# A selective-scan block taken batch by batch, with half of its input projection and half of its output product moved into the scan

## The edit

- Only the u half of the projection stands in front, batch 0 before batch 1, in 16 tiles of 512 tokens, each with its own convolution and SiLU. The weights of w_in are loaded in two halves.
- The root mean squares, the splits and the rows of C of batch 0 are put between the u tiles of batch 1. The rows of C are kept for one batch at a time and copied by ScalarE alone; those of batch 1 follow at the end of the first batch's scan.
- The scan goes through all 128 units of batch 0 and then those of batch 1. The root mean squares and the split of batch 1 stand in the first units of batch 0's scan.
- The gate half (64 products in 16 tiles, each with a SiLU and a reload of the table for the exponentials) is placed between units 6 and 112 of batch 0's scan.
- The output product of batch 0's 4 token tiles (32 products) is placed in batch 1's scan; the other 4 tiles stay behind the scan.
- The spread rows of B have two PSUM banks in place of three. The softplus has one buffer in place of two.

```diff
+GATE_FROM, GATE_TO = 6, 112
+GATE_AT = [GATE_FROM + q * (GATE_TO - GATE_FROM) // (NK * 4) for q in range(NK * 4)]
+CROW_AT = {n: BU - NS + 3 + n for n in range(NS)}
+WO_AT = [BU + 12 + 28 * (q // DC) + 3 * (q % DC) for q in range(TS_ * DC)]
...
+            def to_u(j, part):
+
+                b, c = divmod(j, DC)
+                if j >= 2 and part == 0:
+                    pe.wait_ge(conv_done, j - 1)
+                for e in range(2 * part, 2 * part + 2):
+                    mm = T.matmul(bank(j % 2), WU[:, e, c * P:c * P + P], XNT[:, e, b * S:b * S + S],
+                                  start=(e == 0), stop=(e == EC - 1))
+                if part:
+                    mm.then_inc(u_ps, 1)
...
+            for j in range(NK):
+                to_u(j, 0)
+                if j >= NK - 3:
+                    c_rows(0, 4 * (j - NK + 3))
+                    c_rows(0, 4 * (j - NK + 3) + 1)
+                to_u(j, 1)
+                if j >= NK - 3:
+                    c_rows(0, 4 * (j - NK + 3) + 2)
+                    c_rows(0, 4 * (j - NK + 3) + 3)
+                if j:
+                    to_ssm(j - 1)
+                if j == DC + 1:
+                    mean_square(0)
+                if j == DC + 4:
+                    delta_in(0)
...
             for m in range(UNITS + 4):
                 if m < UNITS:
                     b_rows(m)
                 if m >= 4:
                     sum_states(m - 4)
...
+                for q in range(NK * EC):
+                    if m == GATE_AT[q]:
+                        to_gate(q // EC, q % EC)
...
+                for q in range(TS_ * DC):
+                    if m == WO_AT[q]:
...
+                        out_scan(q // DC, q % DC, bank(5))
-            for i in range(NT):
-                if i >= 2:
+            for i in range(TS_, NT):
+                if i >= TS_ + 2:
                     pe.wait_ge(x_scan, i - 1)
```

On ScalarE, in the front and in the scan:

```diff
+            def silu_gate(q):
+
+                c, b = divmod(q, NB)
+                act.wait_ge(g_ps, q + 1)
+                if b and c >= 2:
+                    act.wait_ge(bs_done, NB)
+                A.activation(GS[:, b, c, :], bank(5), ACT.Silu).then_inc(gs_done, 1)
...
+            for j in range(NK):
+                silu_u(j)
+                if j == DC:
+                    squares(0)
+                if j == DC + 2:
+                    root(0)
+                if j == NK - 3:
+                    A.preload_act_table_set("natural_log_exp_and_others")
+                    for part in range(3):
+                        softplus(0, part)
+                if j >= NK - 3:
+                    for n in range(4 * (j - NK + 3), 4 * (j - NK + 3) + 4):
+                        c_row(0, n)
...
+                if m == 3:
+                    A.preload_act_table_set("natural_log")
+                    root(1)
+                    A.preload_act_table_set("natural_log_exp_and_others")
...
+                for q in range(NK):
+                    if m == GATE_AT[4 * q + 3] + 1:
+                        silu_gate(q)
+                        A.preload_act_table_set("natural_log_exp_and_others")
+                for r in range(NS):
+                    if m == CROW_AT[r] + 1:
+                        c_row(1, r)
```

On VectorE, in the scan:

```diff
+                if m == 6:
+                    scaled_rows(1)
+                if m >= 8 and m % 2 == 0 and (m - 8) // 2 < 12:
+                    split(1, (m - 8) // 2)
+                for i in range(TS_):
+                    if m == WO_AT[DC * i + DC - 1] + 4:
+                        add_scan(i, bank(5))
```

More of the change, by code:

```diff
@@ new lines, in build @@
+        YT = at(o, S); o += S
+        assert o <= 39440
+        D = at(39460, 2 * S).rearrange("p (k t) -> p k t", k=2)
+        SPL = at(39460 + 2 * S, S)
+        WG = at(41000, EC * DI).rearrange("p (c n) -> p c n", c=EC)
+        WO = at(41000, DC * E).rearrange("p (c n) -> p c n", c=DC)
+        DU = at(45096, 2 * S).rearrange("p (k t) -> p k t", k=2)
+        WU = at(46504, EC * DI).rearrange("p (c n) -> p c n", c=EC)
+        GN = 5
+        G = at(46504, GN * S).rearrange("p (k t) -> p k t", k=GN)
@@ new lines, in build @@
+        PN = [GS[0:SP_, 1, DC - 1, :], at(46504 + GN * S, S, SP_)]
+        BS = [at16(46120, S, SP_), at16(52480, S, SP_)]
+        CS = at16(52736, S, SP_)
+        WX = at(50600, DC * SP_).rearrange("p (c n) -> p c n", c=DC)
+        AC = at(51240, P)
+        CP = at(51368, DC * 7).rearrange("p (c n) -> p c n", n=7)
+        LW = at(51424, 1, SP_)
+        WD = at(51425, DI, RK)
+        PICK = at16(small + 144, NS * P, SP_).rearrange("p (n m) -> p n m", n=NS)
+        SS, SQ, RMS, RES2 = (GS[0:SP_, 1, c, :] for c in range(3, 7))
@@ L292, in build @@
+        WB = at16(R0 + 8192 + (DC + 2) * S, 2 * S, SP_).rearrange("p (k t) -> p k t", k=2)
         o = R0 + 16384
@@ L731, in _, with convolve @@
             dve.wait_ge(ld_scan, 16 * 5)
[L732 to L737, removed]
+            def convolve(j):
+                b, c = divmod(j, DC)
+                dve.wait_ge(u_ps, j + 1)
+                if j >= 2:
+                    dve.wait_ge(u_done, j - 1)
+                ps, cv = bank(j % 2), CV[:, j % 2, :]
                 own.step(V.tensor_scalar(cv, ps, CP[:, c, KC - 1:KC], CP[:, c, KC:KC + 1], ALU.mult, ALU.add))
@@ L746, in _ @@
                         ins.then_inc(conv_done, 1)
[L747 to L767, removed]
+            def scaled_rows(b):
+                dve.wait_ge(rr_done, b + 1)
+                dve.wait_ge(ss_ev, b + 1)
+                V.scalar_tensor_tensor(PN[b], SS, LW[:, 0:1], RMS, ALU.mult, ALU.mult).then_inc(pn_done, 1)
@@ new lines, in split @@
+            def split(b, part):
+                dst, a, done = ((CS, 64, cs_done), (BS[b], RK, bs_done))[part // 6]
+                src, hi, mid, res = (t[a:a + NS] for t in (PN[b], WB[:, 0], WB[:, 1], RES2))
+                if part % 6 == 0:
+                    if part == 0:
+                        dve.wait_ge(pick_done, 1)
+                        dve.wait_ge(pn_done, b + 1)
+                        dve.wait_ge(sq_done, b + 1)
+                        if b:
+                            dve.wait_ge(c_ps, NS)
+                    own.step(V.tensor_copy(hi, src))
+                elif part % 6 == 1:
+                    own.wait()
+                    own.step(V.tensor_tensor(res, src, hi, ALU.subtract))
+                elif part % 6 == 2:
+                    own.wait()
+                    own.step(V.tensor_copy(mid, res))
+                elif part % 6 == 3:
+                    own.wait()
+                    own.step(V.tensor_copy(dst[0:NS], hi))
+                elif part % 6 == 4:
+                    own.step(V.tensor_copy(dst[32:32 + NS], mid))
+                else:
+                    own.wait()
+                    V.tensor_tensor(dst[64:64 + NS], res, mid, ALU.subtract).then_inc(done, 1)
@@ L798, in gate, with add_scan @@
                     dve.wait_ge(y_done, k)
[L799 to L806, removed]
+                V.scalar_tensor_tensor(YT, U[:, b, c, :], CP[:, c, 6:7], bank(6 + k % 2), ALU.mult, ALU.add)\
+                 .then_inc(y_read, 1)
+            def add_scan(i, ps):
+                dve.wait_ge(wo_ps, i + 1)
+                V.tensor_tensor(X[:, i, :], X[:, i, :], ps, ALU.add).then_inc(x_scan, 1)
+            dve.wait_ge(ln_tr, 3 * NT)
+            own.step(V.memset(CS, 0.0))
+            own.step(V.memset(BS[0], 0.0))
+            own.step(V.memset(BS[1], 0.0))
+            own.wait()
+            V.tensor_copy(PICK, const("pick", SP_).unsqueeze(2).broadcast_to([SP_, NS, P])).then_inc(pick_done, 1)
+            for j in range(NK):
+                convolve(j)
+                if j == DC + 3:
+                    scaled_rows(0)
+                    for part in range(6):
+                        split(0, part)
+                if j == DC + 4:
+                    for part in range(6, 12):
+                        split(0, part)
+                if j == NK - 2:
                     delta(0)
-            dve.wait_ge(c_ev_act, NS // 2)
             times_b(0)
@@ L1146, in _ @@
             evac_ln(2)
[L1147 to L1152, removed]
-            A.activation(SQ, bank(4, 2)[0:SP_], ACT.Square).then_inc(sq_done, 1)
-            A.activation(SS, bank(4, 2)[0:SP_], ACT.Copy).then_inc(ss_ev, 1)
@@ L1155, in _, with silu_u, squares @@
-            act.wait_ge(ms_ps, 1)
-            own.step(A.activation(RMS, bank(6, 2)[0:SP_], ACT.Ln, bias=const("eps", SP_)))
-            own.wait()
-            A.activation(RMS, RMS, ACT.Exp, scale=-0.5).then_inc(rr_done, 1)
+            def silu_u(j):
+                b, c = divmod(j, DC)
+                act.wait_ge(conv_done, j + 1)
+                A.activation(U[:, b, c, :], CV[:, j % 2, :], ACT.Silu).then_inc(u_done, 1)
+            def squares(b):
+                act.wait_ge(ssm_ps, b + 1)
+                if b:
+                    act.wait_ge(pn_done, b)
+                    act.wait_ge(cs_done, b)
```

(141 more changed lines are left out.)

139 lines of the change are left out of this document (50 added, 89 removed).

## What the kernel has to compute

```python
proj = hidden_states @ W_in.T                      # 512 -> 2 x 1024
u, gate = jnp.split(proj, 2, axis=-1)
u = silu(causal_conv4(u) + conv_b)                 # per channel, along the tokens
dt, Bm, Cm = jnp.split(u @ Wx.T, [32, 48], axis=-1)
dt, Bm, Cm = _rmsnorm(dt), _rmsnorm(Bm), _rmsnorm(Cm)
delta = softplus(dt @ Wdt.T + dt_bias)
# for every token t: state = exp(delta_t * A) * state + delta_t * u_t * B_t ;  y_t = sum_n state * C_t
y = (y + u * D_param) * silu(gate)
x = x + y @ W_out.T                                # 1024 -> 512
```

## The kernel as it stood

| | us |
|---|---|
| median of 3 runs | 1507.42 (1506.09 to 1508.77) |
| the profiled execution | 1506.38 |
| its span | 1504.6 |
| busy: TensorE, VectorE, ScalarE, GpSimd | 1251.7, 1171.3, 755.4, 557.2 |
| first matmul of the projection starts at | 702.7 |
| first scan instruction starts at | 860.30 |
| output product begins at | 1326.84 |
| one SiLU, 128x1024 from PSUM | 1.02 |
| one table load of ScalarE | 1.28 |
| `times_b` and scan, from one to the next in undisturbed units | 1.71 |

### One profiled run, no edit

One profiled execution on the slowest core, in us unless ns is written; L12 is line 12 of the kernel. 1 busy time (PEld: TensorE's weight loads), 2 busy tenths in 40 slices (PEclk: granted clock), 3 DMA queues, 4 the chain that ended last, 5 costly groups with the idle time before them and its releaser, 6 DMA issues.

```text
span 1504.6 us, 13261 instructions
## 1 busy us (share of the span) xinstructions
PE 1251.7 (83%) x3960; PEld 514.2 (34%) x3960; DVE 1171.3 (78%) x1548; ACT 755.4 (50%) x926; POOL 557.2 (37%) x566
## 2 busy tenths in 40 slices
PE   6788888886678989887999687888788778788998
PEld 3433333322333434333444122222222222234643
DVE  7878888868999999975233799999999999923311
ACT  1248888887988789731111545445444444400100
POOL 0376666641000000000000177777777787710000
PEclk9859999998889999998999599899989989999799
DMA  6000000000000000003000000000010000020000
GB/s 244 1 1 2 1 2 2 2 2 14 15 28 21 18 0 1 0 1 127 0 0 0 0 0 0 1 0 1 0 57 0 1 0 1 0 95 0 1 28 28
DMA packets 16741, 26.21 MB, mean 17 GB/s; under 512 B 7488, under 2 KB 7744, under 8 KB 15904
## 3 DMA queue, kind: packets, MB, share of 16 engines
q1 hardware_dynamic: 16672, 25.37, 4.9%
HBM read 23.13 MB, written 2.10 MB: 17 GB/s over the span
## 4 chain that ended last, share of the span: by engine, by line
PE 37%; DVE 21%; issue 19%; POOL 16%; ACT 5%; DMA 1%; SPq 1%; POOLq 0%; DVEq 0%; ACTq 0%
POOL arena L998 15%; PE psum L1412 7%; DVE arena L636 4%; PE psum L1512 4%; PE psum L1458 3%; DVE arena L567 3%; DVE arena L790 3%; PE psum L1376 3%; PE psum L1262 3%; PE psum L1361 3%; PE psum L1291 2%; PE psum L1473 2%; ACT arena L1076 2%; PE psum L1280 1%; PE psum L1232 1%
## 5 line engine op out<-in xcount | busy, mean ns | idle before, releaser
L1458 PE MATMUL psum<-arena 128*128 128x512 f32 x512 | 309.9, 690 | 92.3 <-POOL arena L998 91.7
L998 POOL TENSOR_TENSOR arena<-arena 128x512 f32<-128x512 f32 x256 | 328.8, 1290 | 86.7 <-DVE arena L790 85.8
L790 DVE TENSOR_TENSOR_SCAN arena<-psum,arena 128x512 f32<-128x512 f32 x256 | 310.2, 1212 | 0.0
L1192 ACT ACTIVATE psum<-arena 128x512 f32<-128x512 f32 x256 | 176.9, 692 | 247.6 <-DVE arena L790 223.4
L1076 ACT ACTIVATE arena<-arena 128x1024 f32<-128x1024 f32 (+2 forms) x210 | 223.9, 1107 | 51.2 <-DVE arena L636 37.7
L636 DVE SCALAR_TENSOR_TENSOR arena<-arena 128x1024 f32<-128x1024 f32 (+2 forms) x182 | 207.0, 1188 | 0.0
L567 DVE TENSOR_REDUCE arena<-psum 128x1 f32<-128x512 f32 x256 | 169.8, 685 | 41.8 <-PE psum L1262 39.4
L1458 PEld LDWEIGHTS psum<-arena 128*128 128x128 f32 x512 | 94.0, 210 | 249.9 <-POOL arena L998 225.7
L1376 PE MATMUL psum<-arena 128*128 128x512 f32 (+1 forms) x352 | 164.9, 630 | 16.1 <-ACT arena L1111 16.1
L783 DVE TENSOR_TENSOR arena<-arena,psum 128x512 f32<-128x512 f32 x256 | 169.6, 663 | 4.0 <-PE psum L1451 3.7
L897 POOL TENSOR_TENSOR arena<-arena 128x4 f32<-128x4 f32 x8 | 8.9, 1114 | 423.8 <-DVE arena L460 423.8
(11 more groups left out here) (153 smaller groups left out, 1495.2 us busy)
## 6 DMA issues: line engine op xcount, KB each, us to landing
arena<-w SPq DMA_DIRECT2D x20, 256.0 KB, 3.0
arena<-w_in SPq DMA_DIRECT2D x1, 4096.0 KB, 12.9
arena<-w SPq DMA_DIRECT2D x1, 2752.0 KB, 19.0
arena<-x SPq DMA_DIRECT2D x2, 1024.0 KB, 9.3
arena<-arena SPq DMA_DIRECT2D x128, 1.0 KB, 1.7
arena<-w_out SPq DMA_DIRECT2D x1, 2048.0 KB, 9.0
arena<-lora_b SPq DMA_DIRECT2D x1, 2048.0 KB, 9.7
out<-arena SPq DMA_DIRECT2D x8, 256.0 KB, 2.0
```

The source lines that it names most:

```text
L790: V.tensor_tensor_scan(HS[m % 4], bank(3 + m % 3), DB[m % 3], 0.0, ALU.mult, ALU.add)\
L998: G_.tensor_tensor(G[:, m % GN, :], HS[m % 4], CR[:, m % NS, b * S:b * S + S], ALU.mult).then_inc(g_done, 1)
L1192: A.activation(bank(3 + m % 3), D[:, k % 2, :], ACT.Exp, scale=AC[:, NS * (k // NB) + n:NS * (k // NB) + n + 1])\
L1458: T.matmul(bank(6 + k % 2), ident, G[:, m % GN, :], start=(n == 0), stop=(n == NS - 1)).then_inc(ysum, 1)
```

## A guess before measuring

The front was taken as bound by TensorE, the scan by VectorE, with TensorE alone behind it. Sum: 1507.4 - 62 (front) - 27.5 (end) + 21.5 (scan) = 1439.4, taken as 1441 us, range 1426 to 1460.

## On the chip

The edit saved 4.3% of the run time.

The kernel after takes 1442.18 us (median of 4 runs, 1435.71 to 1443.57), the kernel before 1506.76 us (median of 4, 1503.2 to 1508.77). The ratio is 0.9565, with a 95% interval of 0.9531 to 0.96: faster by 4.3%. The forecast was 1441 us.

The account below looks back on a forecast made before the run.

Parts of the forecast that it names:

- The front is bound by TensorE: Front before the scan: VectorE's convolution waited 78.2 us for the projection, whose 256 rows are 111.1 us of gapless work.
- a gain of 55.5 us for the gate half: Front: the gate half of the projection leaves it, which takes away 55.5 us.
- 10 us of stalls and some 8 us of tail: Front: what remains as small steps interrupt the u tiles of batch 1 and most of the 39 us tail goes under them.
- front 95 us: Front: its length becomes about 95 us in place of 158, a gain of 62.
- the old 39 us tail: End of the old front: serial small steps on every engine, most of which go under the u tiles of batch 1.
- 8.5 us of VectorE's own additions: Scan: VectorE takes on the second batch's scaled rows, its split and four additions, about 8.5 us, all on the path.
- 13 us for the SiLUs' holds and TensorE's order: Scan: 16 gate SiLUs each hold ScalarE about 3.2 us, some three units ahead; with TensorE's order this costs 13 us.
- The end, 27.5 us: Behind the scan: four tiles of the output product fewer, a gain of 27.5 us.
- Should fit, narrowly: Scan: TensorE gets 55 us on 186.68 busy of 232, where busy rows overlap, so the added work should fit.
- the clock that falls as the way to a slower kernel: Scan: clock falls from 0.90 to the lower level, first batch takes 325 us, ending near 1511; chance of slower 0.02.

## Afterwards

### Why the prediction was right, and where it was not

The forecast of 1441 us was met at 1442.18, but two of its terms were off by about ten microseconds each, in opposite directions. The sum was right partly by luck.

The main cause of the gain is that 64 products of the gate half, 55 us at 0.86 us each, left a front in which TensorE works almost without a gap, and cost next to nothing where they went. With 8 of the 16 gate tiles put back into the front it took 26.3 us more and the kernel 1466.74 us. With all gate work left out of the scan, its first half took 239.5 us in place of 241.7. No run put all 16 tiles back. Twice 26.3 us, an estimate from that run, would make the front 159.0 us, about the 157.6 of the kernel before: batches and small tiles then saved nothing in the front by themselves. The second cause is the output product of the first batch: with it put back behind the scan the kernel took 1464.37 us, 22.2 more.

But the gate's removal is worth this much only together with the new tiling of u. With the gate work simply left out of the kernel before, its front fell from 157.6 to 154.1 us alone. There u of a chunk uses one pair of banks, TensorE stands still until the convolution has read them (3.67 us a chunk), and its clock goes down with it (0.86 in that stretch against 1.00). The 16 small tiles with alternating banks let TensorE go on: in the kernel after it was busy 62.96 of 68 us from 706 to 774 us at a clock of 0.97. The Trainium skill ("TensorE: Matmul & The Clock Gate", section "What's actually happening") describes a clock that has two levels, 1.2 and 2.4 GHz, and goes to the lower one behind idle time. This case's traces agree: eight MATMUL rows of u take 3.43 us back to back, while behind TensorE's wait of 8.45 us near the end of the new front four rows took 3.4.

Point by point:

- "The front is bound by TensorE", a gain of 55.5 us for the gate half: right for the new front (26.3 us for half of it, 27.5 by the products' own time). As a statement on the old front it was incomplete: the row that shows VectorE waiting 78.2 us for TensorE hides that TensorE would wait for VectorE once the filler is gone.
- "10 us of stalls and some 8 us of tail", front 95 us: mis-sized. The front takes 106.4 us and gained 51.2, not 62. This is a step that failed: 38 us of tail were left at its end and not 8. TensorE waited 17.4 us in three waits for copies of the rows of C, which stood behind a SiLU in ScalarE's order, in the first step also behind a table load and the softplus. With the copies put ahead of the SiLU in these steps the front took 91.5 us, and the kernel 1428.65. So this order gave back 15.0 us of what the overlap of the old 39 us tail was to bring. The terms do not add up to the 95 us either: 158 less 55.5 and 39, with 18 added, is 81.5 us. The prediction does not say where the other 13.5 us come from, and measured against its own terms the front was 25 us too long, not 11.
- Scan, 8.5 us of VectorE's own additions: right in kind, too small. The 12 instructions of the split cost 8.2 us (233.5 in place of 241.7 without them), the scaled rows 0.7, the four additions 2.4: 11.3.
- Scan, 13 us for the SiLUs' holds and TensorE's order: wrong. The hold was sized well (3.21 us measured, 3.2 counted), but three banks of exponentials are 5.1 us of work for VectorE, and a hold of 3.2 us goes into that. The scan grew by 12.9 us in all, so about 1.6 is left for this term. That is a net figure: the gate work cost 2.2 us by the run without it, and the second batch's scan lost another 2.3 us in three waits for rows of B, while eight such waits of the kernel before, 2.9 us in all, are no longer there.
- The end, 27.5 us: measured 27.5. The products cost 5.0 us in the second batch's scan, by the run with them put back behind it. This shows only half in the comparison with the kernel before, whose own scan was 2.5 us longer than that run's in the same half.
- "Should fit, narrowly" for TensorE, and the clock that falls as the way to a slower kernel: the clock rose, from 0.90 to 0.97. With the gate work left out it was 0.92 in the same units, so its products, which fill TensorE's pauses, account for most of the rise. They are not the only way to it: with the output product put back behind the scan, TensorE was busy only 179.42 of 227 us in the second batch's scan, at a clock of 0.96. TensorE's busy time of 186.68 in 232 us looked tight, but with 55 us more work it came to 221.59 in 242, 35 us more: rows ran faster at the higher clock, and recorded times of rows overlap.

### What to carry to other kernels

Work moved under a stage bound by another engine is nearly free as long as each hold is shorter than the buffers' lead in time of the bounding engine (3.21 us against 5.1 here, and 2.2 us lost in all); work put on the bounding engine itself costs its full time and a little more (the 12 instructions of the split are 6.9 us of work and cost 8.2). Before the worth of removing work from a "bound" engine is counted, look at what that engine would wait for without it: filler keeps both a pipeline and the clock going. When small steps are woven into a pipeline of three engines, follow each engine's order by hand for a ring: a step that waits for a copy that stands behind something which needs the waiting engine's previous product.

### What the runs showed of the hardware that was not expected

Two of VectorE's small instructions, both of the split of batch 1, take much longer than their twins, at the same places in two kernels. In the timeline of VectorE of the kernel after, from 841 to 877 us:

```profile
841.76 0.95 DVE L781 COPY arena<-arena 16x512 bf16<-16x512 bf16 x1
...
850.19 0.68 DVE L786 TENSOR_TENSOR arena<-arena 16x512 bf16<-16x512 f32 x1
...
867.46 0.28 DVE L781 COPY arena<-arena 16x512 bf16<-16x512 bf16 x1
...
875.82 1.35 DVE L786 TENSOR_TENSOR arena<-arena 16x512 bf16<-16x512 f32 x1
```

and GpSimd's timeline of the same kernel at the first of them:

```profile
840.08 1.27 POOL L1015 TENSOR_TENSOR arena<-arena 128x512 f32<-128x512 f32 x1 [1.38 <-DVE arena L792]
841.30 2.54 POOL L1036 TENSOR_TENSOR arena<-arena 128x512 f32<-128x512 f32 x2
```

The copy ends at 842.71, and the first of GpSimd's two multiplications, which began before it, at about 842.57. At 867.46 the copy starts 0.04 us ahead of GpSimd's multiplication instead, and takes 0.28 us, while that multiplication takes 1.38 us in place of 1.27. At 850.19 it is the same for the subtraction: it starts 0.05 us ahead and keeps its 0.68 us, and GpSimd's multiplication takes 1.77 us. So here the instruction that started first kept its time, and the other got longer. The scans and `times_b`, which have one operand in PSUM, keep 1.22 and 0.66 us beside GpSimd. With the gate work left out the same two took 0.95 and 1.35 us. The Trainium skill ("GPSIMD Engine Reference", section "1. Specifications") states that GpSimd shares its SBUF interfaces with VectorE, with contention for instructions in a 2-port mode or with two SBUF inputs. The trace agrees for the subtraction, which has two SBUF inputs, and the copy loses the same 0.67 us; in which mode the copy ran, it doesn't show. That this is the cause was not tested by a run of its own.

A change of table costs 1.28 us and no more here: at 910.89 the load begins, at 912.19 the SiLU. The Trainium skill ("ScalarE: Activation LUTs", section "What ACT_TABLE_LOAD costs") gives about 1283 ns for the load and 1380 ns more for a drain. The load agrees, the drain isn't seen in this trace.

Open: with the gate work left out of the kernel before, its scan, where only one operand of `times_gate` differs, was 4.9 us shorter (228.9 and 226.6 us in place of 231.3 and 229.1) at a clock of 0.95 in place of 0.90 in its first half. Of the 4.9 us, 2.9 are eight waits of `times_b` for TensorE's rows of B, which the kernel without the gate work does not have. Why the clock held there was not tested.
